# Two-layer cross-attention on eight cores: the first maximum's placement ahead of two loads on one queue, and a bias product taken from the start to step 9

## The chip, the cores and the metric

The kernel runs on all 8 cores of one Trainium2 chip, one batch element on each core; no core talks to another. The metric is the device time in microseconds of the slowest core.

## What is computed

Two cross-attention layers share one context of 1024 rows. The query side is 512 rows of 256 values, in 16 heads of 16.

```python
# layer 0 (biases on q, k, v and output; weights as given)
Q, K, V = x @ Wq.T + bq, ctx @ Wk.T + bk, ctx @ Wv.T + bv
a = softmax(Q K^T / sqrt(16)) V            # per head
x1 = layernorm(a @ Wo.T + bo + x) * ln_gamma + ln_beta
# layer 1 (each weight rounded to -g, 0, +g with g = mean |W|)
q = (layernorm(x1) * ln_gamma + ln_beta) @ quant(Wq).T + bq
k, v = ctx @ quant(Wk).T + bk, ctx @ quant(Wv).T + bv
out = x1 + softmax(q k^T / sqrt(16)) v @ quant(Wo).T + bo
```

## The kernel before

Each engine has a program written out by hand, and semaphores tie the five together. The 512 query rows are worked in two halves of 256, the 16 heads in four groups of four, so there are two layers x two halves = 4 units of 4 groups: 16 groups in all. A group walks the 1024 keys in 8 blocks of 128. So the main loop has 128 **steps**. In step s TensorE (PE) computes the scores of one key block for four heads (`scores`, L644, four matmuls into the PSUM tile `ps`), ScalarE (ACT) takes the exponential (L810, `probs`), and PE multiplies the probabilities of step s-2 with the values (`values`, L666, into `po`).

The softmax needs each row's maximum before its group starts. It is found ahead of time by a second, rougher score product: the **maximum tiles**, 16 for each group (item `("max", G, ...)`). PE fills one PSUM bank of a ring of three (`ring`, L548), VectorE (DVE) reduces it (L866, `negmax`). After a group's 16 tiles DVE joins them (`join_max`, L850, L851, L854), PE transposes them (item `("maxT", G)`, L556), ACT copies the result to `nm_t` (L754), and SyncE's queue (SP) places it into two rows of `q_stack` by a DMA (`place_max`, L442). The first scores of group G wait for that DMA (`max_placed`).

The order of PE's extra items is a table: `plan_items` gives the items ahead of step 0 (`PLAN[-1]`, the start) and those of each step; `TILES_OF` says how many maximum tiles a step has. 22 maximum tiles stand at the start: 16 of group 0, and 6 of group 1. Every engine works through this one order, each the items that are its own. Between the tiles of the start stand single items: `("maxT", 0)` after 18 tiles, and `("bo", 0)` after 20.

Item `("bo", l)` is the **bias product** of layer l: the value bias times the output weights, two matmuls (L607) that read `wo[:, l]`; DVE adds the result to the output bias, which stands in `bcast_rows` (L886). `wo` is loaded by `load_wo` (L410), the four constant rows, copied to all 128 partitions, by the DMA at L465. The sum is used by GpSimd (POOL) in `add_bias`, for layer 0 first in step 17.

The first layer's keys and queries are computed at the start (L516), split into a high and a low part, and copied by DMAs within SBUF into `k_stack` (`stack_k`, L426, 256 KB each) and `q_stack` (`stack_q`, L400, 128 KB each). SP issues these, most of them on the one queue q1, then `load_wo(0)`, the load of `bcast_rows`, and `place_max(0)`. POOL waits for the last of the stacking copies, too, before it sets `k_stack[1]` to ones (L1088).

Layer 1's keys are computed in steps 12, 14, 18 and 23 (L524), split by POOL (L377, L379) and stacked by SP around steps 18 and 26, ahead of `place_max(3)` and `place_max(4)` on the same queue.

Of the kernel before, what the change touches and what calls it, by code (L numbers as in the profile page):

```python
# [26 lines left out]
NL = 2  # L27
# [20 lines left out]
RING = 3  # L48
TILES = GH * QB * KH
# [12 lines left out]
K1_STEPS = (12, 14, 18, 23)  # L62
V1_STEPS = (51, 51, 51, 53)
QUANT_STEPS = (1, 3, 5, 24)
BO1_STEP = 84
ADD_STEPS = (17, 20, 88, 91)


# [21 lines left out]
def unit_of(G):  # L90
    return G // NG


def tiles_of(s):

    return int(TILES_OF[s // (KB * NG)][s % (KB * NG)]) if s < STEPS else 0


def max_tiles(G):
    return [("max", G, j, qb, kh, i) for j in range(2) for qb in range(QB) for kh in range(KH) for i in range(2)]  # L100
# [10 lines left out]
def plan_items():  # L111

    tiles = [t for G in range(GROUPS) for t in max_tiles(G)]
    pro = []
    for c in range(NC):
        pro += [("k", 0, c, kh) for kh in range(KH)] + [("q0", c)]
    pro += [("v", 0, n) for n in range(2)]
    between = {3 + 3 * n: ("v", 0, 2 + n) for n in range(2)}
    between[TILES + RING - 1] = ("maxT", 0)
    between[TILES + RING + 1] = ("bo", 0)  # L120
    for n, tile in enumerate(tiles[:FIRST_TILES]):
        if n in between:
            pro.append(between[n])
        pro.append(tile)
    side = {s: [] for s in range(STEPS + 1)}
    side[0].append(("gam",))
    for G in range(1, GROUPS):
        side[KB * G - (3 if G in LATE_TURNS else 4)].append(("maxT", G))
    for n, item in enumerate([("k", 1, c, kh) for c in range(NC) for kh in range(KH)]):
        side[K1_STEPS[n]].append(item)  # L130

    for n in range(KB // 2):
        side[V1_STEPS[n]].append(("v", 1, n))
    side[BO1_STEP].append(("bo", 1))
    for u in range(UNITS - 1):
        end = KB * NG * (u + 1)
        for qb in range(QB):
            side[end + O_AFTER[u]].append(("o", u, qb))
        if u < 2:
            side[end + TURN].append(("xnT", u))  # L140
            side[end + PROJECT_Q1].append(("q1", u))
    side[STEPS] += [("dens",)] + [("o", UNITS - 1, qb) for qb in range(QB)]
    plan = {-1: pro}
    for s in range(STEPS + 1):

        at = FIRST_TILES + sum(tiles_of(n) for n in range(s))
        mine = tiles[at:at + tiles_of(s)]
        late = [x for x in side[s] if x[0] == "maxT" or x in AFTER_TILES]
        plan[s] = mine[:1] + [x for x in side[s] if x not in late] + mine[1:] + late
    return plan  # L150


PLAN = plan_items()
ORDER = [item for s in range(-1, STEPS + 1) for item in PLAN[s]]
NUMBER = {item: n for n, item in enumerate(ORDER)}
# [13 lines left out]
def build_program():  # L169
# [15 lines left out]
    with ExitStack() as es:  # L185
# [51 lines left out]
        bo = bcast_rows[:, 0:NL, :]  # L237
# [86 lines left out]
        def wait_emptied(eng, item):  # L324

            kind = item[0]
            if item in FULL_NUMBER:
                eng.wait_ge(part_full, FULL_NUMBER[item] + 1)
            elif item in PART_NUMBER:
                eng.wait_ge(part_low, PART_NUMBER[item] + 1)  # L330
            elif kind == "xnT":
                eng.wait_ge(x1_full, item[1] + 1)
            elif kind == "o":
                eng.wait_ge(y_ready, QB * item[1] + item[2] + 1)
            elif kind in BY_SCALAR_KINDS:
                eng.wait_ge(scalar_emptied, BY_SCALAR[item] + 1)
            else:
                eng.wait_ge(vector_emptied, BY_VECTOR[item] + 1)
# [7 lines left out]
        def part_src(item):  # L346

            if item[0] == "k":
                cs = slice(BANK * item[3], BANK * item[3] + BANK)
                buf = k_split_next if item[1:3] == (0, 1) else k_split[:].bitcast(F32R)  # L350
                return buf[:, 0, cs], buf[:, 1, cs]
            buf = q_split_next if item == ("q0", 1) else q_split
            return buf[:, 0, :], buf[:, 1, :]
# [30 lines left out]
        def stack_q(eng, i, w, c):  # L384

            if w == 0:
                item, at, queries = ("q0", c), 0, slice(0, SQ)

                eng.wait_ge(zeros_set, c + 1)
            else:  # L390
                item, at, queries = ("q1", w - 1), HQ * c, slice(HQ * (w - 1), HQ * w)

                eng.wait_ge(scores_full, KB * NG * w)
            for part, ready in ((0, part_high), (1, part_low)):
                eng.wait_ge(ready, PART_NUMBER[item] + 1)
                src = part_src(item)[part][:, at:at + queries.stop - queries.start]
                for t in range(len(Q_PART)):
                    if Q_PART[t] == part:
                        row = DH * (LANES * t + i)
                        eng.dma_start(q_stack[row:row + DH, 4 * c:4 * c + 4, i, queries].bitcast(F32),  # L400
                                      src[SRC * i:SRC * i + SRC, :].bitcast(F32)).then_inc(q_stacked[w, c, i], 16)
# [3 lines left out]
        def _(sp):  # L405
# [3 lines left out]
            def load_wo(l):  # L409
                sp.dma_start(wo[:, l], w_out[l].rearrange("(c p) n -> p c n", p=P)).then_inc(w_in[l, O], 16)  # L410

            def stack_k(l, g):

                c, rows = g // 2, slice(SRC * (g % 2), SRC * (g % 2) + SRC)
                if l == 1 and g == 0:

                    wait_k_stacked(sp, 0, 1)
                    wait_q_stacked(sp, 0, 1)
                buf = k_split_next if (l, c) == (0, 1) else k_split[:].bitcast(F32R)
                last = PART_NUMBER["k", l, c, KH - 1]  # L420
                for part, ready in ((0, part_high), (1, part_low)):

                    sp.wait_ge(ready, last + 1)
                    for t in range(len(K_PART)):
                        if K_PART[t] == part:
                            sp.dma_start(k_stack[l][LANES * DH * t:LANES * DH * (t + 1), 2 * g:2 * g + 2, :].bitcast(F32),  # L426
                                         buf[rows, part, :].bitcast(F32)).then_inc(k_stacked[l, g], 16)
# [11 lines left out]
            def place_max(G):  # L439
                g, half = G % NG, unit_of(G) % 2  # L440
                wait_emptied(sp, ("maxT", G))
                sp.dma_start(q_stack[KROWS:KROWS + 2, 2 * g:2 * g + 2, :, HQ * half:HQ * half + HQ].rearrange(  # L442
                    "k j i n -> k (j i) n").bitcast(F32), nm_t[:, G % 2, :].bitcast(F32)).then_inc(max_placed[G % 2], 16)
# [17 lines left out]
            for g in range(2, NG):  # L461
                stack_k(0, g)
            stack_q(sp, 0, 0, 1)
            load_wo(0)
            sp.dma_start(bcast_rows[:], row_consts.unsqueeze(0).to_broadcast([P, 2 * NL, D])).then_inc(bcast_in, 16)  # L465
            place_max(0)
            for s in range(STEPS):
                if s % KB == KB - PLACE_MAX and s < STEPS - KB:
                    place_max(s // KB + 1)
# [24 lines left out]
        def _(pe):  # L494
# [32 lines left out]
            def project_out(dst, item, c):  # L527

                _, u, qb = item

                after = QB if (u, c) == (UNITS - 1, NC - 1) else 0
                pe.wait_ge(attn_ready, QB * (NC * u + c) + qb + 1 + after)
                return nc.tensor.matmul(dst[:, 0:D], attn[:, c, P * qb:P * qb + P], wo[:, u // 2, c, :],  # L533
                                        start=(c == 0), stop=(c == NC - 1))

            def fill(item):
                dst = start_item(item)
                kind = item[0]
                if kind == "max":
                    _, G, j, qb, kh, i = item  # L540
                    g, l, half = G % NG, G // (2 * NG), unit_of(G) % 2
                    c = g // 2
# [283 lines left out]
        def _(dve):  # L826
# [30 lines left out]
            def empty(item):  # L857
                kind, src = item[0], bank_of(item)
                dve.wait_ge(ring_full, NUMBER[item] + 1)
                if kind == "max":  # L860
                    _, G, j, qb, kh, i = item
                    col = qb * GH + j * LANES + i
                    if item == max_tiles(G)[0] and G >= 2:
# [283 lines left out]
```

## Time and profile before

| | us |
|---|---|
| median of 3 runs | 324.01 |
| the three runs | 323.5, 324.01, 324.44 |
| profiled execution: span of the slowest core (core 0) | 322.8 |
| spans of the eight cores | 320.7 to 322.8 |
| PE busy | 275.2 (85%) |
| DVE busy | 218.5 (68%) |
| ACT busy | 168.0 (52%) |
| POOL busy | 80.0 (25%) |
| chain that ended last: DMA, and SP's issuing | 17%, and 6% |

The profile gives the profiled execution's span, from the first to the last instruction, and no separate time for it; it stands 1.2 us under the median of the runs. A row with ten-part digits shows 40 slices of the span, 8.07 us each. PE is the busiest engine, and nearly without a gap over long stretches; its largest gaps lie in slices 4 and 6 to 7 of the 40, and around 108 and 127 us.

### The profile page before, as it was taken

The page shows a single profiled execution, that of the slowest core. Times are in us where ns is not written, and L with a number is a line of the kernel's source. Part 1 is how long each engine was busy: PE and PEld are TensorE (multiplying, and loading weights), DVE is VectorE, ACT ScalarE, POOL GpSimd, SP SyncE. Part 2 cuts the span into 40 slices and gives each one's busy share as a digit, 9 for nine tenths or more (in the row PEclk, how much of TensorE's full clock was granted, in tenths as well). Part 3 has the DMA queues.
Part 4 walks back from the last instruction along what each step waited for, and adds up shares of the span by engine and source line. Part 5 has one row for each costly group of instructions (what it writes and reads, how often), then busy time and mean ns, then how long its engine had stood idle before and what let it go on. Part 6 is the DMA issues. An engine that isn't in the chain of part 4 may idle for free.

```text
span 322.8 us, 6733 instructions; the slowest of 8 cores (320.7 to 322.8 us)
## 1 busy us (share of the span) xinstructions
PE 275.2 (85%) x2026; PEld 169.5 (53%) x2026; DVE 218.5 (68%) x410; ACT 168.0 (52%) x211; POOL 80.0 (25%) x74
## 2 busy tenths in 40 slices
PE   0790970899999597699999999999999999999992
PEld 0580720656565354356557665565555565655541
DVE  1850680578678486287976788978979898778024
ACT  1562100255656354165777656558775656466760
POOL 8475000995140294100413000004160000000000
PEclk9998765789999889699999999999999999999997
DMA  6879999002007529100005100000050000010001
GB/s 179 251 115 130 124 133 163 24 2 66 19 1 139 78 64 130 20 19 4 16 3 99 18 19 1 18 2 18 3 106 13 17 11 9 22 33 16 12 8 35
DMA packets 10993, 17.28 MB, mean 54 GB/s; under 512 B 1744, under 2 KB 7760, under 8 KB 10960
## 3 DMA queue, kind: packets, MB, share of 16 engines
q1 hardware_dynamic: 9744, 14.76, 25.1%
q0 software_dynamic: 672, 1.57, 3.6%
q10 hardware_dynamic: 544, 0.52, 0.5%
q8 instruction: 19, 0.31, 0.5%
q14 instruction: 14, 0.11, 0.2%
HBM read 4.79 MB, written 0.52 MB: 16 GB/s over the span
## 4 chain that ended last, share of the span: by engine, by line
PE 64%; DMA 17%; SPq 6%; DVE 5%; issue 4%; ACT 2%; POOL 1%; DVEq 0%; ACTq 0%; POOLq 0%
PE po L666 19%; PE ring L548 18%; PE ps L644 18%; DMA wo<-w_out 7%; DMA q_stack<-nm_t 6%; SPq L426 4%; DMA q_stack<-q_split 3%; PE ring L524 3%; PE ring L533 2%; PE ps L516 2%; DVE negmax L866 2%; DMA late<-w_qkv 2%; DVE w_hl L958 1%; PE ring L556 1%; SPq L437 1%
## 5 line engine op out<-in xcount | busy, mean ns | idle before, releaser
L866 DVE TENSOR_REDUCE negmax<-ring 128x1 f32<-128x512 f32 x256 | 166.5, 688 | 55.4 <-PE ring L548 53.4
L810 ACT ACTIVATE probs<-ps 128x1024 f32<-128x1024 f32 x128 | 130.8, 1023 | 99.9 <-PE ps L644 98.6
L548 PE MATMUL ring<-k_stack,q_stack 96*128 96x512 f32 x256 | 108.9, 457 | 10.6 <-DMA q_stack<-q_split 7.3
L644 PE MATMUL ps<-q_stack,k_stack 128*128 128x256 f32 x512 | 88.7, 297 | 9.2 <-DMA q_stack<-nm_t 9.2
L644 PEld LDWEIGHTS ps<-q_stack,k_stack 128*128 128x128 f32 x512 | 77.2, 195 | 28.2 <-issue 22.5
L548 PEld LDWEIGHTS ring<-k_stack,q_stack 96*128 96x128 f32 x256 | 48.0, 199 | 50.0 <-issue 48.8
L666 PE MATMUL po<-probs,vx 128*32 128x256 f32 x768 | 63.1, 401 | 0.0
L666 PEld LDWEIGHTS po<-probs,vx 128*32 128x32 f32 x768 | 15.3, 109 | 24.8 <-issue 24.7
L906 DVE RECIPROCAL dens<-dens 128x64 f32<-128x64 f32 (+1 forms) x32 | 15.8, 524 | 8.5 <-DMA dens<-o_raw 8.5
L666 PE MATMUL po<-probs,k_split 128*32 128x256 f32 x256 | 20.2, 391 | 0.5 <-ACT o_raw L777 0.5
L1059 POOL TENSOR_TENSOR rstd<-var,mhalf 128x2 f32<-128x2 f32 x4 | 2.9, 714 | 67.2 <-DVE var L836 67.2
L516 PE MATMUL ps<-ctx_hl,w_hl 128*128 128x512 f32 x24 | 8.4, 518 | 10.4 <-DVE w_hl L958 10.4
L1088 POOL MEMSET k_stack<- 32x8192 f32 x1 | 6.9, 6922 | 26.7 <-DMA q_stack<-k_stack 26.7
L400 POOL DMA_DIRECT2D q_stack<-q_split x15 | 7.9, 535 | 19.8 <-DVE q_split L377 18.0
L516 PEld LDWEIGHTS ps<-ctx_hl,w_hl 128*128 128x128 f32 x24 | 5.9, 254 | 12.2 <-issue 11.0
L754 ACT CAST nm_t<-ring 8x256 fp32r<-8x256 f32 x16 | 5.7, 358 | 9.0 <-PE ring L556 8.2
L533 PE MATMUL ring<-wo,attn 128*128 128x256 f32 x32 | 8.6, 397 | 1.8 <-DVE attn L928 1.8
L607 PE MATMUL ps<-wo,cols 128*128 128x256 f32 x4 | 2.0, 667 | 9.4 <-DMA wo<-w_out 9.4
L377 POOL CAST k_split<-full 128x512 fp32r<-128x512 f32 x4 | 2.4, 609 | 27.8 <-DMA k_stack<-k_split 16.2
L666 PEld LDWEIGHTS po<-probs,k_split 128*32 128x32 f32 x256 | 5.2, 108 | 6.9 <-issue 5.0
L734 ACT COPY vx<-ps 128x512 f32<-128x512 f32 x4 | 2.3, 608 | 11.4 <-PE ps L516 11.4
L533 PEld LDWEIGHTS ring<-wo,attn 128*128 128x128 f32 x32 | 5.6, 189 | 4.8 <-issue 4.2
(99 smaller groups left out, 196.2 us busy)
## 6 DMA issues: line engine op xcount, KB each, us to landing
k_stack<-k_split SPq DMA_DIRECT2D x18, 256.0 KB, 7.0
k_stack<-k_stack SPq DMA_DIRECT2D x6, 256.0 KB, 17.5
probs<-ctxT SPq DMA_DIRECT2D x2, 512.0 KB, 7.4
dens<-o_raw SPq DMA_DIRECT2D x15, 64.0 KB, 1.9
attn<-o_raw SPq DMA_DIRECT2D x15, 64.0 KB, 2.0
q_stack<-q_split SPq DMA_DIRECT2D x12, 64.0 KB, 3.9
q_stack<-q_split POOLq DMA_DIRECT2D x12, 64.0 KB, 3.5
late<-w_qkv ACTq DMA_DIRECT2D x2, 256.0 KB, 6.1
```

Of the source, the lines that this page charges most:

```text
L400: eng.dma_start(q_stack[row:row + DH, 4 * c:4 * c + 4, i, queries].bitcast(F32), src[SRC * i:SRC * i + SRC, :].bitcast(F32)).then_inc(q_st ...
L426: sp.dma_start(k_stack[l][LANES * DH * t:LANES * DH * (t + 1), 2 * g:2 * g + 2, :].bitcast(F32), buf[rows, part, :].bitcast(F32)).then_inc ...
L516: mm = nc.tensor.matmul(dst, a, b, start=(n + c == 0), stop=(n + c == len(pairs) + NC - 2))
L524: mm = nc.tensor.matmul(dst, a, b, start=(c + part == 0), stop=(c + part == NC))
L533: return nc.tensor.matmul(dst[:, 0:D], attn[:, c, P * qb:P * qb + P], wo[:, u // 2, c, :], start=(c == 0), stop=(c == NC - 1))
L548: mm = nc.tensor.matmul(dst, q_stack[0:KROWS, 2 * g + j, i, at:at + P], k_stack[l][0:KROWS, 2 * g + j, BANK * kh:BANK * kh + BANK], start= ...
L644: mm = nc.tensor.matmul(ps[:, s % 2, i, HQ * j:HQ * j + HQ], k_stack[l][:, 2 * g + j, P * kb:P * kb + P], q_stack[:, 2 * g + j, i, HQ * ha ...
L666: mm = nc.tensor.matmul(po[HROWS * h:HROWS * h + VCOLS, :], v[:, h, :], probs[:, s % PROBS, HQ * h:HQ * h + HQ], start=(kb == 0), stop=(kb ...
L810: nc.scalar.activation(probs[:, s % PROBS, :], ps[:, s % 2].rearrange("p i n -> p (i n)"), ACT.Exp, scale=SCALE).then_inc(probs_ready, 1)
L866: nc.vector.tensor_reduce(negmax[:, G % 2, kh, col:col + 1], src, AX.X, ALU.max, negate=True).then_inc(vector_emptied, 1)
L906: nc.vector.reciprocal(d, d).then_inc(dens_inverted, 1)
L1088: nc.gpsimd.memset(k_stack[1][KROWS:P].rearrange("p h n -> p (h n)").bitcast(F32), 1.0).then_inc(k_ones_set, 1)
```

## The change

Three edits. The bias product of layer 0 leaves the start and becomes an item of step 9; the second layer's stays in step 84. On SP's queue `place_max(0)` is moved up, from behind the loads of `wo[:, 0]` and `bcast_rows` to ahead of them. Nothing is added or taken out.

```diff
-BO1_STEP = 84
+BO_STEPS = (9, 84)
...
     between[TILES + RING - 1] = ("maxT", 0)
-    between[TILES + RING + 1] = ("bo", 0)
...
-    side[BO1_STEP].append(("bo", 1))
+    for l in range(NL):
+        side[BO_STEPS[l]].append(("bo", l))
...
             stack_q(sp, 0, 0, 1)
+            place_max(0)
             load_wo(0)
             sp.dma_start(bcast_rows[:], row_consts.unsqueeze(0).to_broadcast([P, 2 * NL, D])).then_inc(bcast_in, 16)
-            place_max(0)
```

SP's queue from the last stacking copies of layer 0 on, before:

```order
L426 DMA k_stack<-k_stack 32x2x1024 x6
L400 DMA q_stack<-k_stack 16x4x512 x3
L410 DMA wo<-w_out 128x2x256
L465 DMA bcast_rows<-row_consts 128x1024
L442 DMA q_stack<-nm_t 2x4x256 x2
L473 DMA res<-x 128x4x256
```

The same place now:

```order
L426 DMA k_stack<-k_stack 32x2x1024 x6
L400 DMA q_stack<-k_stack 16x4x512 x3
L442 DMA q_stack<-nm_t 2x4x256
L410 DMA wo<-w_out 128x2x256
L466 DMA bcast_rows<-row_consts 128x1024
L442 DMA q_stack<-nm_t 2x4x256
L473 DMA res<-x 128x4x256
```

The first placement (L442) stands right behind the stacking copies; the two loads now follow it, and with it SP's wait for the first maximum.

PE from the last tiles of group 0's maximum to the scores of step 0 (L644), the difference:

```order
 L548 MATMUL ring<-k_stack,q_stack 128x512 x12
 L556 MATMUL ring<-cols,nm_parts 8x128 x2
-L548 MATMUL ring<-k_stack,q_stack 128x512 x2
-L607 MATMUL ps<-wo,cols 128x256 x2
-L548 MATMUL ring<-k_stack,q_stack 128x512 x2
+L548 MATMUL ring<-k_stack,q_stack 128x512 x4
 L644 MATMUL ps<-q_stack,k_stack 128x256 x4
```

The bias product (L607) no longer stands between the tiles; the last two tiles of the start follow the others directly, and then come the first scores.

PE in step 9, the difference:

```order
 L548 MATMUL ring<-k_stack,q_stack 128x512
 L666 MATMUL po<-probs,vx 32x256 x4
+L607 MATMUL ring<-wo,cols 128x256 x2
 L548 MATMUL ring<-k_stack,q_stack 128x512 x2
 L644 MATMUL ps<-q_stack,k_stack 128x256 x4
```

The product stands behind the values' product of step 9 and ahead of that step's second and third maximum tile, and it takes a bank of the ring of three where it had one of `ps`.

## Rows read from the trace of the kernel before

**Rows 1.** The page, 40 slices of the span, busy tenths of PE and DMA.

```profile
PE   0790970899999597699999999999999999999992
...
DMA  6879999002007529100005100000050000010001
```

**Rows 2.** The chain that ended last, 15 to 75 us: start, length, what.

```profile
35.58 21.06 DMA wo<-w_out
...
56.78 2.04 PE ps L607 x4
58.82 0.85 PE ring L548 x2
```

**Rows 3.** Instructions in order of time: start, length, instruction [idle before <-what ended it].

```profile
36.21 0.48 SPq L465 DMA_DIRECT2D bcast_rows<-row_consts  x1
...
46.01 1.37 PE L548 MATMUL ring<-k_stack,q_stack 96*128 96x512 f32 x2
...
46.49 0.75 SPq L442 DMA_DIRECT2D q_stack<-nm_t  x1
...
56.31 6.92 POOL L1088 MEMSET k_stack<- 32x8192 f32 x1 [26.71 <-DMA q_stack<-k_stack]
...
59.00 0.42 DVE L886 TENSOR_TENSOR bcast_rows<-ps,bcast_rows 128x256 f32<-128x256 f32 x1 [10.83 <-PE ps L607]
...
59.47 0.93 PE L644 MATMUL ps<-q_stack,k_stack 128*128 128x256 f32 x4
```

**Rows 4.** DMA issues of the whole span: count, KB each, us to landing.

```profile
dens<-o_raw SPq DMA_DIRECT2D x15, 64.0 KB, 1.9
...
bcast_rows<-row_consts SPq DMA_DIRECT2D x1, 512.0 KB, 21.7
```

**Rows 5.** Stretches of core 0: us, busy us (and instructions) of PE, PEld, DVE, ACT, POOL; clock, DMA share, GB/s.

```profile
48.00:54.00 6.00, 0.00 (x0) 0.00 (x0) 0.17 (x1) 0.00 (x0) 0.00 (x0) 0.50 1.05 126
54.00:56.00 2.00, 0.00 (x0) 0.00 (x0) 0.00 (x0) 0.00 (x0) 0.00 (x0) 0.50 1.12 218
56.00:57.00 1.00, 0.22 (x1) 0.25 (x2) 0.00 (x0) 0.00 (x0) 0.69 (x1) 0.50 0.93 366
...
60.10:63.50 3.40, 2.37 (x14) 1.63 (x12) 3.20 (x8) 1.59 (x2) 3.14 (x1) 1.00 0.00 0
63.50:66.90 3.40, 3.40 (x15) 2.01 (x16) 1.51 (x3) 1.48 (x2) 3.14 (x2) 0.50 0.01 2
66.90:108.00 41.10, 41.02 (x320) 24.76 (x318) 32.47 (x59) 25.26 (x30) 15.08 (x12) 1.00 0.29 55
...
131.80:138.60 6.80, 6.26 (x29) 3.62 (x30) 2.67 (x4) 2.05 (x2) 1.02 (x1) 0.50 0.02 4
```

**Rows 6.** PE in order of time, 62 to 136 us.

```profile
63.44 0.68 PE L548 MATMUL ring<-k_stack,q_stack 96*128 96x512 f32 x1 [0.68 <-DVE negmax L866]
...
68.89 0.63 PE L644 MATMUL ps<-q_stack,k_stack 128*128 128x256 f32 x4
...
70.60 0.64 PE L644 MATMUL ps<-q_stack,k_stack 128*128 128x256 f32 x4
...
77.89 0.65 PE L644 MATMUL ps<-q_stack,k_stack 128*128 128x256 f32 x4
...
79.84 0.64 PE L644 MATMUL ps<-q_stack,k_stack 128*128 128x256 f32 x4
...
111.17 1.07 PE L644 MATMUL ps<-q_stack,k_stack 128*128 128x256 f32 x4 [3.25 <-DMA q_stack<-nm_t]
```

**Rows 7.** The chain that ended last, whole span: layer 1's bias product.

```profile
237.68 0.86 PE ring L607 x4
```

**Rows 8.** The chain that ended last, 60 to 135 us.

```profile
95.54 0.38 ACT o_raw L777
```

**Rows 9.** POOL in order of time, 55 to 250 us.

```profile
87.38 0.61 POOL L377 CAST k_split<-full 128x512 fp32r<-128x512 f32 x1 [9.54 <-ACT full L721]
```

**Rows 10.** A stretch of core 5, columns as in rows 5.

```profile
127.00:137.20 10.20, 6.49 (x29) 3.83 (x30) 2.67 (x4) 2.22 (x3) 1.02 (x1) 0.50 0.21 27
```

## The prediction

> **What bounds the kernel now.** I read the page first. PE is busy nearly everywhere, and its row of 40 slices has two deep holes near the start, in slices 4 and 6 to 7, while the DMA row stands at 9 and 10 tenths [rows 1]. So between about 24 and 56 us the core waits for transfers, and after that it is PE's own work that sets the pace: in the stretch from 66.9 to 108 us PE is busy 41.02 of 41.10 us, DVE only 32.47 [rows 5].
>
> Next the chain of waits, in order of time, around the second hole. It runs through the load of `wo`, issued at 35.58 and landed 21.06 us later, at 56.64, then through the bias product, 2.04 us from 56.78, two maximum tiles, 0.85 us, and the first scores [rows 2]. Those scores start at 59.47 [rows 3]. The load is not slow by itself; it stands behind the stacking copies. POOL, which waits for the last of these and not for `wo`, resumes at 56.31 [rows 3], only 0.33 us ahead of `wo`'s landing.
>
> The third look is at who could have gone first. The maximum's placement was issued at 46.49 [rows 3], so its data was ready 10 us before PE moved. PE's own list held it back: the bias product and two tiles stand ahead of the scores. The placement's landing isn't shown. It is issued last on its queue, and `bcast_rows`, the transfer ahead of it, was issued at 36.21 [rows 3] and landed 21.7 us later, so at about 57.9 [rows 4]. Without the move of the placement, taking the bias product out would bring the scores to about 58.1 at best.
>
> **Part 1: the start of the scores.** In the changed kernel nothing stands on PE between the tiles and the scores, and nothing stands on SP's queue between the stacking copies and the placement. The two last tiles need only a free bank and run at about 47.4, in the hole, behind the two that now start at 46.01 [rows 3]. What gates the scores is the placement's landing. It is 8 KB. The copies ahead of it are done when POOL resumes, 56.31 [rows 3]. I take 56.4 for the start of the scores: 59.47 - 56.4 = **3.1 us earlier**. Bounds: the placement can't pass the copies, but it uses few of the 16 DMA engines, and these may be through before the slowest; the moved rate rises from 126 GB/s before 54 us to 218 GB/s after [rows 5], when the loads begin on the engines that are free. So 55.0 is the early end (4.5 us gained). The late end is a placement that has its whole time from issue to landing still ahead of it when the copies are done: the small copies that SP issues into an empty queue take 1.9 us [rows 4], 56.3 + 1.9 = 58.2, scores at 58.3 (1.2 us gained). I take the middle value, since `wo`, 256 KB on the same queue, landed 0.33 us after POOL resumed, and a transfer that is queued evidently doesn't begin its time at the end of the one before.
>
> What of it is behind the placement: SP now reaches the loads of `wo` and `bcast_rows` only after the first maximum is ready, at about 47.3 instead of 35.58. They still queue behind copies that last until 56.3, need 57.9 - 56.3 = 1.6 us after these, and land at about 58. Their first reader now is step 9, around 75 us; 17 us of cover. If that cover went, PE would stand in step 9 for what is missing. The next item on SP's queue is the placement of group 1 in step 6, so nobody waits for SP.
>
> The Trainium skill, "DMA: Bandwidth & Descriptors", section on queues, rings and completion order, says that a transfer's semaphore write lands after every earlier write of the same DMA engine. By that rule the placement lands with or right after the copies on its own engines, which is the middle value and not the late one.
>
> **Part 2: steps 0 to 3.** From the scores of step 0 (59.47) to those of step 4 (68.89 [rows 6]) go 9.4 us. They hold 3, 2, 3 and 2 maximum tiles. At full clock a step with two tiles takes 70.60 - 68.89 = 1.71 us and one with three 79.84 - 77.89 = 1.95 us [rows 6]. Two things stretch them now. PE runs at half clock, 1.2 GHz, until 60.1 and again from 63.5 to 66.9. Between these it has gaps: busy 2.37 of 3.40 us, while DVE is busy 3.20 [rows 5], and one gap of 0.68 us is ended by DVE's reduce [rows 6]. DVE is late because it gets the bias sum and two tiles at 58.8 to 59.7, in the moment when the scores start. In the changed kernel these two tiles are reduced in the hole, and the bias sum comes in step 9. PE then needs: steps 0 and 1 at half clock, the scores 0.85 each and five tiles at 0.43 (two took 0.85 [rows 2]), 3.9 us, and 0.3 for the small product and for handing over; steps 2 and 3 at full clock 1.95 + 1.71 = 3.7. Sum 7.8, with half clock until about 60.1 or 60.6 as now: **1.6 us less**. Bounds: nothing, if the second stretch at half clock returns; and 2.4 if the clock rises half a step earlier.
>
> The second stretch at half clock follows one in which PE was busy 70%, and the full clock of 66.9 follows one in which it was busy all the time [rows 5]. The Trainium skill, "TensorE: Matmul & The Clock Gate", Part 1, says that the gate follows how busy PE was recently; by that rule, and the trace agrees, filling the gaps takes the second stretch away.
>
> **Part 3: the bias product in step 9.** At the start it cost 2.04 us at half clock, in front of everything [rows 2]; that is already in part 1. In step 9 it runs at full clock. The second layer's product, the same four records in the same place of a step, costs 0.86 us [rows 7], and PE has no gap there to hide it [rows 5]: **0.9 us more**. DVE's sum (0.42 us [rows 3]) has room beside it, since PE gets longer by more than DVE does. It takes a bank of the ring, so one tile later waits for it; at most DVE's 0.4 us, and I count nothing, since DVE has 8.6 us free of 41.1. POOL wants the sum in step 17.
>
> **Does the gain last?** PE waits twice more, 3.25 us before 111.17 for the placement of group 3 [rows 6], and again until 132, where the last row of rows 5 begins. The chain there goes back to ACT's copy of `o_raw` at 95.54 [rows 8], which is paced by PE's step 17, then SP's issues and the copies behind them. So these waits move along with PE. The only chain with its own date is POOL's, from 56.31: it sets ones, quantizes, and then has 9.54 us to spare before its split of layer 1's keys at 87.38 [rows 9]. A shift of 4 us leaves 5.
>
> **The sum.** -3.1 - 1.6 + 0.9 = -3.8 us. The profiled span is 322.8, the median 324.0, 1.2 us more; no other time of that execution is given. 322.8 - 3.8 + 1.2 = **320.2**. Its own range: part 1 one microsecond either way and about 0.6 for the clock phases of later restarts, 318.6 to 321.2.
>
> **The rivals.**
>
> *A. The placement lands late*, 1.2 us gained in part 1 instead of 3.1. For it: the 1.9 us of a small copy; against it: `wo`'s 0.33 us. 324.0 - 1.2 - 1.6 + 0.9 = 322.1. The Trainium skill, "DMA: Bandwidth & Descriptors", has a fixed cost of about 2 us for each DMA, most of it the confirmation of the write; by that figure, as an estimate, the scores would start near 58.3 too, if the cost began only at the queue's end.
>
> *B. The second stretch at half clock returns*, with part 2 at nothing: 324.0 - 3.1 + 0.9 = 321.8. For it: the steps have the same tiles, and DVE needs 3.20 us of 3.40 there [rows 5]; against it, DVE starts without its arrears.
>
> *C. The gain is absorbed later*: the waits that end at 111.17 and 132 have a date that PE doesn't set, and grow by what was won. Then only little is left, 323.8. Against it speak the chain and POOL's 9.54 us.
>
> *D. Slower*: PE restarts at half clock after each of the three holes, and how long it stays there differs by core. After the third, core 0 stays 6.8 us [rows 5], core 5 stays 10.2 [rows 10]: 3.4 us more at half clock, worth up to 1.7. The shift puts every restart elsewhere. The slowest core decides, so it would take such a stretch more at all three restarts on one core, 3 x 1.7 = 5.1 us, to pass the 3.8 won: 325.3. It decides from the third such stretch on.
>
> **Chances.** Forecast 0.60, A 0.12, B 0.18, C 0.06, D 0.04. About 0.3%, 1.0 us, is what a measurement of this kernel can tell from no change. Forecast, A and B are faster by more than that, 0.90; C is within it, 0.06; D is slower, 0.04. The range that holds 8 in 10 takes in the forecast's own and most of A and B: 318.4 to 322.3.
>
> **What the changed profile would show.** The chain no longer goes through `wo`; it goes from the stacking copies through the placement (`nm_t`) to PE's scores. POOL resumes at 56.3 as before, and the scores of step 0 start at 56.4 (58.3 under A). The scores of step 4 start at about 64.2 (66 under B), and in the stretch after 60 us PE has no gaps. In step 9 the bias product takes 0.86 us, and step 9 lasts 2.8. The wait of about 3.3 us for group 3's placement comes 3.8 us earlier and is as long as before; if it is longer, C holds. The prediction is wrong if the scores of step 0 wait for anything but the placement, or if the bias product waits for its loads.

## The result, and the profile after

The change made the kernel slower: 325.93 us, the median of 13 runs, against 324.44 for the kernel before beside it. The ratio is 1.0046, with a 95% interval of 1.0025 to 1.0068, so 1.5 us more (0.8 to 2.2), where 3.8 less were forecast. Some single executions of most kernels here take 5 to 15 us more, with one die (four of the eight cores) at a lower clock; ratios leave them out.

The slowest core of the profiled execution is core 1, with a span of 324.2 us. PE in order of time, the rows that answer to the last one of [rows 3] and to [rows 6]:

```profile
56.52 1.19 PE L644 MATMUL ps<-q_stack,k_stack 128*128 128x256 f32 x4 [7.42 <-DMA q_stack<-nm_t]
...
60.50 0.63 PE L548 MATMUL ring<-k_stack,q_stack 96*128 96x512 f32 x1
63.65 0.77 PE L548 MATMUL ring<-k_stack,q_stack 96*128 96x512 f32 x1 [2.52 <-DVE negmax L866]
...
69.39 0.65 PE L644 MATMUL ps<-q_stack,k_stack 128*128 128x256 f32 x4
...
78.50 0.65 PE L644 MATMUL ps<-q_stack,k_stack 128*128 128x256 f32 x4
...
79.89 1.13 PE L607 MATMUL ring<-wo,cols 128*128 128x256 f32 x4
...
81.31 0.64 PE L644 MATMUL ps<-q_stack,k_stack 128*128 128x256 f32 x4
...
112.59 1.19 PE L644 MATMUL ps<-q_stack,k_stack 128*128 128x256 f32 x4 [3.11 <-DMA q_stack<-nm_t]
```

The scores of step 0 start at 56.52, released by the placement, where they started at 59.47. But those of step 4 start at 69.39, where they started at 68.89. A lead of 3 us is gone within four steps, and PE stands 2.52 us for DVE. The other cores show the same: the four steps take 12.7 to 13.9 us on the eight cores, where they took 7.9 to 9.4.

DVE in order of time at the same place (an instruction that waits inside the engine shows it in its length, not as idle time):

```profile
58.24 0.69 DVE L866 TENSOR_REDUCE negmax<-ring 128x1 f32<-128x512 f32 x1 [8.26 <-PE ring L548]
58.85 0.15 DVE L878 TENSOR_SCALAR gam<-ring 128x4 f32<-128x4 f32 x1
59.11 4.36 DVE L882 TENSOR_SCALAR thr<-gam 128x4 f32<-128x4 f32 x2
59.26 4.22 DVE L866 TENSOR_REDUCE negmax<-ring 128x1 f32<-128x512 f32 x3
```

And POOL:

```profile
56.52 6.92 POOL L1088 MEMSET k_stack<- 32x8192 f32 x1 [26.24 <-DMA q_stack<-k_stack]
63.82 1.58 POOL L1016 TENSOR_SCALAR late<-res,thr 128x512 f32<-128x512 f32 x1 [0.38 <-DVE thr L882]
```

The two instructions of L882 work out layer 1's quantizing thresholds: four numbers for each partition, from the SBUF tile `gam` to the SBUF tile `thr`. The instruction ahead of them, of the same size but from PSUM, takes 0.15 us. These take until 63.47, and POOL's memset of `k_stack[1]` ends at 63.44. The kernel before has the same row, shorter:

```profile
61.60 1.67 DVE L882 TENSOR_SCALAR thr<-gam 128x4 f32<-128x4 f32 x2
```

There the memset runs from 56.31 to 63.23 [rows 3], and the thresholds end at 63.27. So an end near 63.4 was there before; what came earlier only waited longer for it.

Stretches of core 1 of the changed kernel, with the columns of [rows 5]:

```profile
59.10:63.50 4.40, 2.03 (x6) 1.44 (x6) 4.37 (x5) 1.02 (x1) 4.34 (x1) 0.50 0.01 2
63.50:67.70 4.20, 4.05 (x17) 2.55 (x18) 1.55 (x3) 1.02 (x1) 3.74 (x3) 0.50 0.00 0
67.70:107.00 39.30, 39.30 (x308) 24.13 (x307) 30.88 (x57) 24.16 (x28) 14.49 (x12) 1.00 0.24 49
```

DVE counts as busy while it stands. PE is at half clock without a break until 67.7, and the other cores until 66.9 to 70.4; before, four cores had a stretch at full clock from 60.1 to 61.3 on, and all were there at 68.2.

### The profile page after: what moved, and what is told of

It is laid out like the page before. It is cut to its first block, busy times and chain, and to the rows that moved or that the text cites. A ratio compares the mean times of both kernels' runs of the same rounds, so it can differ in the third digit from the quotient of the medians.

```text
span 324.2 us, 6733 instructions; the slowest of 8 cores (321.8 to 324.2 us)
## 1 busy us (share of the span) xinstructions
PE 277.7 (86%) x2026; PEld 170.5 (53%) x2026; DVE 221.9 (68%) x410; ACT 168.2 (52%) x211; POOL 80.0 (25%) x74
## 4 chain that ended last, share of the span: by engine, by line
PE 68%; DMA 13%; SPq 6%; DVE 5%; issue 4%; ACT 2%; POOL 0%; DVEq 0%; ACTq 0%; POOLq 0%
PE ring L548 20%; PE po L666 20%; PE ps L644 19%; DMA q_stack<-nm_t 7%; SPq L426 4%; DMA probs<-ctxT 3%; DMA q_stack<-q_split 3%; DVE negmax L866 3%; PE ring L524 3%; PE ring L533 2%; PE ps L516 2%; PE ring L556 1%; SPq L400 1%; SPq L437 1%; DVE dens L925 1%
## 5 line engine op out<-in xcount | busy, mean ns | idle before, releaser
L866 DVE TENSOR_REDUCE negmax<-ring 128x1 f32<-128x512 f32 x256 | 168.5, 715 | 62.5 <-PE ring L548 61.0
L548 PE MATMUL ring<-k_stack,q_stack 96*128 96x512 f32 x256 | 110.4, 463 | 12.2 <-DMA q_stack<-q_split 7.2
L644 PE MATMUL ps<-q_stack,k_stack 128*128 128x256 f32 x512 | 89.8, 299 | 15.4 <-DMA q_stack<-nm_t 15.4
L644 PEld LDWEIGHTS ps<-q_stack,k_stack 128*128 128x128 f32 x512 | 78.2, 197 | 34.7 <-issue 29.2
L516 PE MATMUL ps<-ctx_hl,w_hl 128*128 128x512 f32 x24 | 8.8, 525 | 10.7 <-DVE w_hl L958 10.4
L516 PEld LDWEIGHTS ps<-ctx_hl,w_hl 128*128 128x128 f32 x24 | 5.7, 252 | 12.9 <-issue 12.0
L721 ACT ACTIVATE full<-ring,cols,gam 128x512 f32<-128x512 f32 (+1 forms) x8 | 5.2, 671 | 5.4 <-PE ring L524 5.4
```

Of the source, the lines that this page charges most:

```text
L516: mm = nc.tensor.matmul(dst, a, b, start=(n + c == 0), stop=(n + c == len(pairs) + NC - 2))
L548: mm = nc.tensor.matmul(dst, q_stack[0:KROWS, 2 * g + j, i, at:at + P], k_stack[l][0:KROWS, 2 * g + j, BANK * kh:BANK * kh + BANK], start= ...
L644: mm = nc.tensor.matmul(ps[:, s % 2, i, HQ * j:HQ * j + HQ], k_stack[l][:, 2 * g + j, P * kb:P * kb + P], q_stack[:, 2 * g + j, i, HQ * ha ...
L866: nc.vector.tensor_reduce(negmax[:, G % 2, kh, col:col + 1], src, AX.X, ALU.max, negate=True).then_inc(vector_emptied, 1)
```

## The experiments

Two causes could be named: the thresholds that wait for the memset ("lock"), and PE's clock. All kernels below were timed beside the kernel before. Those with idle matmuls add PE work whose results are overwritten; nothing that is computed is left out in any.

**Thresholds from PSUM, in the changed kernel and in the kernel before.**

```diff
-    nc.vector.tensor_scalar(gam[:], src[:, 0:4], 1.0 / (D * D), None, ALU.mult).then_inc(vector_emptied, 1)
-    dve.wait_ge(vector_emptied, BY_VECTOR[item] + 1)
+    nc.vector.tensor_scalar(gam[:], src[:, 0:4], 1.0 / (D * D), None, ALU.mult)
     for n, sign in enumerate((0.5, -0.5)):
-        op = nc.vector.tensor_scalar(thr[:, n, :], gam[:], QUANT_EPS, sign, ALU.add, ALU.mult)
-    op.then_inc(thr_ready, 1)
+        op = nc.vector.tensor_scalar(thr[:, n, :], src[:, 0:4], sign / (D * D), sign * QUANT_EPS, ALU.mult, ALU.add)
+    op.then_inc(vector_emptied, 1)
```

ACT and POOL, which waited for `thr_ready`, now wait for the emptied bank.

> The changed kernel, but the thresholds (L882) are worked out from the PSUM bank and not from the SBUF tile `gam`; same arithmetic, same place in the program. Theory (lock): in the changed kernel the two small tensor_scalar instructions of L882, SBUF to SBUF, can't start while POOL's memset of `k_stack[1]` runs (56.5 to 63.4 us), and hold DVE, PE and ACT for 4.3 us; read from PSUM they take under 0.2 us each beside the memset. Then the scores of step 4 start near 64.4 (69.4 in the changed kernel) and the time is 320.5 to 321.5 against 324.4 before. Rival (load): the memset and the two weight loads slow whatever DVE does at that time, so the stall stays about 4 us wherever the numbers are read; time as the changed kernel, 325.9. Rival (clock): the stall matters little and PE's half clock until 67 to 70 us is what costs; then the scores of step 4 come 1 us earlier at most.

> The kernel before, with the thresholds worked out from the PSUM bank in the same way. Theory (lock): the kernel before has the same stall in a shorter form, 1.3 to 1.7 us on every core from the thresholds to the memset's end; without it the scores of step 4 come about 1.5 us earlier and the time is about 322.7. Rival (load): no difference, 324.4.

Measured: e1 322.35 us, ratio to before 0.995 (0.9932 to 0.9969); e2 322.49, 0.9948 (0.9928 to 0.9968). DVE in e1, core 2:

```profile
58.29 0.15 DVE L878 TENSOR_SCALAR gam<-ring 128x4 f32<-128x4 f32 x1
58.36 0.22 DVE L880 TENSOR_SCALAR thr<-ring 128x4 f32<-128x4 f32 x2
```

The same memset runs beside them, and both thresholds are done in 0.22 us. The edit changes two things, the source of the numbers and DVE's own wait between `gam` and the thresholds; e6 below keeps that wait and is quick too, so it's the source. That settles lock against load, in both kernels: with 1.0046 for the changed kernel, the stall was worth 1% there and 0.5% in the kernel before. But e1's time is 1 to 2 us over what was expected, and equal to e2's. With the lock gone from both, the changed order, which also pays 0.9 us in step 9, still wins nothing. The stretches of e1, core 2, tell why:

```profile
55.90:60.00 4.10, 3.96 (x14) 3.33 (x15) 2.15 (x6) 1.02 (x1) 4.00 (x1) 0.50 0.20 77
60.00:64.40 4.40, 4.40 (x19) 2.77 (x19) 2.35 (x5) 2.05 (x2) 4.03 (x2) 0.50 0.01 2
64.50:69.80 5.30, 5.13 (x42) 2.75 (x41) 4.78 (x10) 3.07 (x3) 4.86 (x5) 1.00 0.01 3
```

PE is busy from 55.9 on and stays at half clock to 64.4 (61.4 to 64.4 on the eight cores). In e2 five cores are at full clock by 60.5, and three at 65.2 to 66.2. PE starts about 3 us earlier in e1 and works at half speed: its steps 0 to 3 take 9.0 to 10.1 us. What the clock costs shows within e2, where the five cores take 6.9 to 7.3 us for these steps and the three 9.1 to 9.4. A stretch of core 3, then one of core 4:

```profile
58.90:65.80 6.90, 6.67 (x46) 4.52 (x45) 6.80 (x14) 3.90 (x4) 6.53 (x3) 0.98 0.00 1
```

```profile
59.10:66.10 7.00, 6.91 (x29) 4.91 (x27) 5.36 (x11) 3.07 (x3) 6.63 (x3) 0.50 0.00 1
```

**One half of the change at a time.** e3 is the kernel before with the placement moved ahead of the two loads; the bias product stays at the start. e4 is the changed kernel with the placement moved back behind them; the product stays in step 9. The edit of e3, and that of e4:

```diff
             stack_q(sp, 0, 0, 1)
+            place_max(0)
             load_wo(0)
             sp.dma_start(bcast_rows[:], row_consts.unsqueeze(0).to_broadcast([P, 2 * NL, D])).then_inc(bcast_in, 16)
-            place_max(0)
```

```diff
             stack_q(sp, 0, 0, 1)
-            place_max(0)
             load_wo(0)
             sp.dma_start(bcast_rows[:], row_consts.unsqueeze(0).to_broadcast([P, 2 * NL, D])).then_inc(bcast_in, 16)
+            place_max(0)
```

> The kernel before with only the first placement moved up on SP's queue; the bias product stays at the start. Theory: the scores wait for the product, which waits for `wo`, landing at 56.6 as before; no difference within 0.3%, 324.4. Rival: `wo`, now issued 12 us later, lands later, and the time rises by as much.

> The changed kernel with the first placement put back behind the two loads; the bias product stays in step 9. Theory (lock): the scores of step 0 start at about 58.1, but the thresholds still wait for the memset's end at 63.4, so the scores of step 4 start where the changed kernel has them (about 69.4), and the product in step 9 adds 0.9: 325.4 to 326.0, as the changed kernel. Rival (the sum of the prediction): 1.4 us earlier at the start, 1.6 less in steps 0 to 3, 0.9 more in step 9: 322.3.

Measured: e3 323.89, ratio 1.0002 (0.9983 to 1.002); e4 326.22, 1.0065 (1.0038 to 1.0092). e3 is as the lock theory had it, and e4 0.2 us over its range. The whole loss comes with the product's move, and the placement's move alone is nothing. In e4 the placement lands later, the scores start at 58.6, and the thresholds are due at 61.19 and wait less; POOL's memset is the second row:

```profile
61.19 2.42 DVE L882 TENSOR_SCALAR thr<-gam 128x4 f32<-128x4 f32 x2
```

```profile
56.65 6.92 POOL L1088 MEMSET k_stack<- 32x8192 f32 x1 [26.60 <-DMA q_stack<-k_stack]
```

Due at 59.11, 61.19 or 61.60, they end at 63.47, 63.61 and 63.27, each time within 0.05 us of the memset's end at 63.44, 63.57 and 63.23. So it is on all eight cores of the kernel before, the changed kernel, e3 and e4.

**Idle matmuls in the hole.** They keep PE busy while it waits for the placement. e5 is e1 with them.

```diff
             for item in PLAN[-1]:
                 fill(item)
+            for _ in range(40):
+                nc.tensor.matmul(po[:], q_stack[0:KROWS, 0, 0, 0:P], k_stack[0][0:KROWS, 0, 0:HQ], start=True, stop=True)
```

> e1_thr_psum with 40 idle matmuls (96 rows, 256 columns, into `po`, which nobody reads) between PE's last tile of the start and the first scores, so that PE is busy from 48 to about 55 us. Theory (clock): in e1 PE began at 56 us but stayed at half clock until 61.4 to 64.4, so that steps 0 to 3 took 9 us, and the early start bought little; with a PE that is at full clock when the placement lands, steps 0 to 3 take about 7.3 us at DVE's pace, the scores of step 4 start 2 to 2.5 us earlier than in e1, and the time is about 320.2. Rival (DVE): steps 0 to 3 are held by DVE's ten reduces and ACT, not by PE's clock; under 0.7 us gained. Rival (later): a date further on takes it back.

Measured: 319.13, ratio 0.9836 (0.9809 to 0.9863), 3.2 us under e1 by the medians and 3.7 by the ratios. The idle matmuls and the stretch behind them, core 6:

```profile
49.00:56.60 7.60, 7.51 (x41) 7.23 (x41) 1.18 (x2) 0.00 (x0) 0.00 (x0) 0.62 1.05 154
56.60:65.00 8.40, 7.89 (x58) 5.33 (x59) 6.99 (x16) 4.77 (x5) 7.99 (x2) 1.00 0.10 39
```

The scores of step 0 start at 56.62 at full clock and those of step 4 at 63.42, 6.8 us later, where e1 (core 2) took 10.1. The clock was the second cause. It is about as large as the first: taking the lock out of the changed kernel won 3.6 us by the medians and 3.1 by the ratios, and the two can't be ranked.

**The memset in two parts**, in the changed kernel; the thresholds stay in SBUF.

```diff
+            nc.gpsimd.memset(k_stack[1][KROWS:P, 3:].rearrange("p h n -> p (h n)").bitcast(F32), 1.0
+                             ).then_inc(k_ones_set, 1)
             wait_k_stacked(pool, 0, 1)
             wait_q_stacked(pool, 0, 1)
-            nc.gpsimd.memset(k_stack[1][KROWS:P].rearrange("p h n -> p (h n)").bitcast(F32), 1.0
+            nc.gpsimd.memset(k_stack[1][KROWS:P, 0:3].rearrange("p h n -> p (h n)").bitcast(F32), 1.0
                              ).then_inc(k_ones_set, 1)
```

> The changed kernel with POOL's memset of `k_stack[1]` in two parts: five eighths, which no stacking copy reads, ahead of POOL's wait for the copies (from about 31 us), and three eighths behind it, 2.6 us from 56.4. The thresholds stay as they are, from SBUF. Theory (lock): the thresholds, due at 59.1, find POOL done and take under 0.5 us, and the time is that of e1, 322.3. Rival: DVE is held by something else that ends at 63.4, and the time stays at 325.9.

Measured: 323.3, ratio 0.9975 (0.9956 to 0.9994). POOL, then DVE, core 3:

```profile
57.70 2.65 POOL L1090 MEMSET k_stack<- 32x3072 f32 x1 [21.89 <-DMA q_stack<-k_stack]
```

```profile
60.44 0.24 DVE L882 TENSOR_SCALAR thr<-gam 128x4 f32<-128x4 f32 x2
```

The memset ends at 60.35 and the thresholds, due at 60.44, take 0.24 us from SBUF. This is the lock shown from the other side: the same instruction is quick when the memset is over. The time is 1 us over e1's. The difference stands in the clock further on: behind group 3's placement seven of e6's eight cores fall to half clock, and two of e1's. Why is open.

**The bias product where PE waits** (in e1), and **all three edits**.

```diff
-BO_STEPS = (9, 84)
-ADD_STEPS = (17, 20, 88, 91)
+BO_STEPS = (23, 84)
+ADD_STEPS = (25, 26, 88, 91)
```

> e1_thr_psum with the bias product in step 23 in place of 9, and POOL's two first additions in steps 25 and 26. PE waits behind step 23 for the placement of group 3, 3.3 us in the kernel before, so the product is hidden there. Theory: 0.9 us less than e1, about 321.5. Rival: the product was no cost in step 9, and the time is that of e1.

> e1, e5 and e7 together: thresholds from PSUM, 40 idle matmuls in the hole, bias product in step 23. If the gains add up: 322.3 - 2.2 - 0.9 = 319.2. If a later date absorbs them: not below 320.5.

Measured: e7 319.45, ratio 0.9856 (0.9832 to 0.9881); e8 319.5, 0.9843 (0.9811 to 0.9875). The product's price in step 9 is as reckoned: from the scores of step 8 to those of step 10 e1 takes 78.28 - 73.76 = 4.52 us and e7 77.58 - 73.92 = 3.66, so 0.86. PE of e7, core 6, at group 3's placement:

```profile
105.26 1.03 PE L607 MATMUL ring<-wo,cols 128*128 128x256 f32 x4
105.94 0.59 PE L548 MATMUL ring<-k_stack,q_stack 96*128 96x512 f32 x1
108.14 0.71 PE L644 MATMUL ps<-q_stack,k_stack 128*128 128x256 f32 x4 [1.62 <-DMA q_stack<-nm_t]
```

The wait is down to 1.62 us, and PE goes on at full clock behind it on all eight cores. e7 is 2.9 us under e1, more than the 0.9 expected. The rest fits the clock: behind the two later holes e1's cores have 10.7 us at half clock on average and e7's 6.8, and half of that difference is 1.9 us, an estimate. The gains don't add up in e8. PE waits longer there again; core 5, its slowest:

```profile
106.25 0.76 PE L644 MATMUL ps<-q_stack,k_stack 128*128 128x256 f32 x4 [2.13 <-DMA q_stack<-nm_t]
```

Four of its cores keep the full clock behind this hole, and the other four have 3.4 us at half clock. Behind the last hole five cores have 6.8 us at half clock and three 10.2, where in e7 all have 6.8. So at least part of what the idle matmuls win at the first hole is lost at the others; e5, e7 and e8 can't be told apart.

**The two orders at one clock.** The kernel before with the thresholds from PSUM, and idle matmuls ahead of its bias product: 40 in e9, 60 in e11.

> The kernel before with the two side causes taken out: thresholds from PSUM, and the 40 idle matmuls in the hole, ahead of the bias product. Beside e5_filler, which is the changed order with the same two edits, it prices the change alone. Theory: PE waits for `wo` until 56.6, the product takes 0.9 us at full clock, the scores of step 0 start near 58.2, 1.7 to 2 us behind e5; e5 pays 0.9 in step 9; so e9 takes 0.8 to 1.2 us longer than e5, about 320.2. Rival: the order is worth the 3 us of the prediction even so: 322. Rival: nothing, 319.1.

> e9_before_filler with 60 idle matmuls for 40. In e9 the idle matmuls ended at 54.2, PE stood 2.3 us until `wo` landed, and 7 of 8 cores fell back to half clock at the start of the bias product; so e9 didn't compare the two orders at one clock. With 60 the idle matmuls end at about 56.3. Theory: the full clock is kept, the scores of step 0 start near 58.1, and the time is 0.8 to 1.5 us over e5_filler: 320 to 320.6. Rival: the order before is slower for another reason, and the time stays at 323.

Measured: e9 323.55, ratio 0.9974 (0.9957 to 0.9992); e11 322.08, 0.9926 (0.99 to 0.9953). In e9 the idle matmuls ended too early:

```profile
46.65 7.50 PE L674 MATMUL po<-k_stack,q_stack 96*128 96x256 f32 x40
56.44 2.04 PE L607 MATMUL ps<-wo,cols 128*128 128x256 f32 x4 [2.29 <-DMA wo<-w_out]
```

Behind the gap of 2.29 us the product runs at half clock again, 2.04 us. (It was six of the eight cores that fell back, not seven as the later expectation says.) With 60, the clock holds on all eight cores, but on three of them the idle matmuls now run over. Core 7, the slowest, is the worst of these; its product starts at 58.70:

```profile
48.79 10.07 PE L674 MATMUL po<-k_stack,q_stack 96*128 96x256 f32 x60
58.70 1.03 PE L607 MATMUL ps<-wo,cols 128*128 128x256 f32 x4
```

e5 is 2.9 us under e11. Some part of it is the overrun: core 7's memset starts at 57.50, and in the kernel before the product starts 0.47 us behind the memset, so the product could have started at 57.97, 0.7 us sooner (an estimate). So the order of the change is worth something, about 2 us, once neither the lock nor the clock takes it, and its size is not settled more closely than that.

**The clock alone.** The changed kernel with the 40 idle matmuls, thresholds from SBUF.

> The changed kernel with the 40 idle matmuls and nothing else: PE is at full clock when the placement lands, but the thresholds are still read from SBUF. Theory (lock): the stall ends at 63.4 all the same, the scores of step 2 come no earlier, PE falls back to half clock in the gap of 3 us; time 324.5 to 326, as the changed kernel. Rival (clock): the clock is what costs, and the time falls to 320 to 321.

Measured: 326.53, ratio 1.007 (1.0049 to 1.0091). DVE, then PE, core 4:

```profile
58.38 5.05 DVE L885 TENSOR_SCALAR thr<-gam 128x4 f32<-128x4 f32 x2
```

```profile
59.15 0.39 PE L548 MATMUL ring<-k_stack,q_stack 96*128 96x512 f32 x1
63.60 0.77 PE L548 MATMUL ring<-k_stack,q_stack 96*128 96x512 f32 x1 [4.06 <-DVE negmax L869]
```

The idle matmuls kept PE at full clock, so the thresholds were due sooner and waited longer, PE stood 4.06 us and fell back to half clock. The lock comes first: with it, a PE at full clock is worth nothing; without it, 3.2 us.

**Idle matmuls in the two later holes too**, in e8.

```diff
+HOLES = {24: 20, 32: 44}
...
+                if s in HOLES:
+                    pe.wait_ge(probs_ready, s - 1)
+                    for _ in range(HOLES[s]):
+                        nc.tensor.matmul(ps[:, s % 2, 0, 0:HQ], q_stack[0:KROWS, 0, 0, 0:P],
+                                         k_stack[0][0:KROWS, 0, 0:HQ], start=True, stop=True)
                 if kb == 0:
                     pe.wait_ge(max_placed[G % 2], (G // 2 + 1) * 16)
```

> e8_all with idle matmuls in the two later holes as well, 20 ahead of the scores of step 24 and 44 ahead of those of step 32, into the PSUM tile that these scores are about to write, so that PE is busy while it waits for the placement. Theory (clock): PE keeps its full clock through both, each stretch at half clock of 3.4 to 10 us after them goes, and the time falls by 2 to 4 us under e8, to 315.5 to 317.5. Rival: DVE and ACT set the pace behind the holes, and the time stays within 1 us of e8, 319.5.

Measured: 316.93, ratio 0.9764 (0.9742 to 0.9785): 7.5 us under the kernel before, and the fastest of all. Stretches of core 0, the holes being the first and the third:

```profile
103.70:106.20 2.50, 2.50 (x21) 2.34 (x20) 1.02 (x2) 0.04 (x1) 0.00 (x0) 1.00 0.41 54
106.20:120.30 14.10, 14.10 (x116) 8.39 (x116) 11.30 (x20) 8.69 (x10) 12.89 (x11) 1.00 0.58 88
120.30:125.80 5.50, 5.47 (x45) 5.24 (x44) 0.69 (x2) 0.14 (x1) 1.93 (x2) 1.00 0.69 88
125.80:140.00 14.20, 14.00 (x115) 8.28 (x116) 12.17 (x24) 8.76 (x10) 1.02 (x1) 1.00 0.04 12
```

No stretch at half clock is left behind either hole, on any core, where the kernel before has 3.4 to 6.8 us behind the one and 6.8 to 10.2 behind the other.

## Why the prediction was wrong, point by point

**Part 1, the start of the scores: right.** Forecast 56.4, measured 56.52 (55.95 to 56.80 on the eight cores), and the placement releases them. Rival A, the late landing, is out, and the 2 us of fixed cost that it drew on didn't show behind a busy queue: the scores and POOL, which waits for the last copy, resume in the same 0.01 us. Nobody waited for the two loads. (The DMA row of [rows 1] reads 9 tenths in both holes, not 9 and 10; nothing hangs on it.)

**Part 2, steps 0 to 3: the step that failed.** It gave 7.8 us; core 1 took 69.39 - 56.52 = 12.9. It failed twice. First, it took DVE's arrears at 60 us for the two tiles and the bias sum. About as much again was the thresholds' wait for the memset, 1.67 us with a fixed end, for which the sum had no term; in the changed kernel it was 4.36. It was to be read in the trace of before: 1.67 us for eight small numbers, beside 0.15 for the instruction ahead of it. The rule stood in the Trainium skill, "SBUF — State Buffer", section on who interferes with whom: DVE's `tensor_scalar` can take a mode that needs the port pair it shares with GpSimd, and whoever comes second blocks until the other's instruction ends. The runs agree for these operands: 4.36 us against a memset, 0.22 from PSUM beside the same memset, 0.24 from SBUF behind it. Second, it took PE's rise to full clock at 60.1 as a date. The bias product, 2.04 us of PE work at 56.78, had gone from in front of it. Without it PE was at half clock until 61.4 or later even in e1, where nothing stalls. That the product is what brought the rise forward is argued, not shown: e3 has six cores at full clock by 61.0, and the changed kernel, which differs from it only in the product's place, none before 66.9, but the length of the stall differs between them too. That the clock is the price is shown by e5, and within e2. The second stretch at half clock did stay away in e1, where the gaps were filled; but the first lasted about 1 to 4 us longer than the sum had it.

**Part 3, the product in step 9: right.** Forecast 0.9, measured 0.86 between e1 and e7. Step 9 lasts 81.31 - 78.50 = 2.81 us, forecast 2.8.

**"Does the gain last?": wrong in one sentence.** The later waits did move with PE (3.11 and 4.63 us, as long as before or shorter). But the sentence on "the only chain with its own date", POOL's, with 9.54 us to spare, looked at who waits for POOL by semaphore. The memset is in that chain, and DVE waits for its end without a semaphore, with nothing to spare.

**The rivals.** B had the half clock come back and part 2 win nothing. The half clock was there on every core, but part 2 lost 3.5 us (12.9 against 9.4), more than B allowed, since the wait for the memset came on top. C had a later date that absorbs the gain; it is the nearest to what happened, but was looked for at 111 us and not at 63. D, the only one that had the kernel slower, with a chance of 0.04, was not it: it looked for more half clock at all three restarts, and the loss stands at the first and in step 9. The sum by the measured terms: the scores of step 4 come 0.5 us later than before and step 9 adds 0.9, together 1.4, and the median rose by 1.5.

## What to carry to other kernels

Before an instruction is moved earlier, look in the trace for instructions near it whose length is many times that of their like, and for what ends with them. The wait found here had no idle time and no releaser in the profile, and nothing that came earlier got past it. Where small DVE numbers come from PSUM anyway, work them out from there while GpSimd has a long instruction. And a hole ahead of a transfer's landing cost twice here, as waiting and as half clock behind it; idle matmuls up to the landing took off 3.2 us in the first hole (e5 against e1) and 2.6 in the other two (e12 against e8).

## What the runs showed of the hardware that was not expected

- Eight numbers held DVE for 4.36 us, and the next three reduces behind them, with no idle time shown. The same operation with a PSUM source ran in 0.22 us beside the same memset.
- The length of a gap on PE didn't settle whether the clock fell behind it. In e9 six cores fell to half clock behind gaps of 1.55 to 2.29 us, and two kept the full clock behind 1.20 and 1.48; in e7 all eight kept it behind 1.23 to 1.69, and in e8 four kept it behind 2.14 to 2.42. What else decides is open. Core 7 of e9, which fell at 57.0, then core 0 of e8, which did not:

```profile
56.64 0.89 PE L607 MATMUL ps<-wo,cols 128*128 128x256 f32 x2 [1.55 <-DMA wo<-w_out]
```

```profile
105.63 0.59 PE L644 MATMUL ps<-q_stack,k_stack 128*128 128x256 f32 x3 [2.42 <-DMA q_stack<-nm_t]
```

- In e1 PE was at work again from 55.9 and stayed at half clock until 64.4; in the kernel before it was at work from 56.8, with the bias product first, and had the full clock at 60.1 on core 0.
- DVE's join of the two maxima (L850, two SBUF inputs, eight numbers), 0.17 us at its shortest, took 0.78 us in e1, beside POOL's quantizing, which reads SBUF, and ended at 67.89, 0.02 us behind POOL's instruction:

```profile
67.11 0.78 DVE L850 TENSOR_TENSOR nm<-negmax 128x8 f32<-128x8 f32 x1
```
